# Row order of the packed query and key tiles, and the step at which two loads are issued, in a cross-attention kernel

## The edit

The row of slot s and dimension d in `qpack` and `kpack` was 16 s + d and is now 6 d + s: each pack writes every sixth of 96 partitions in place of 16 adjacent ones. The queries and the keys change alike, so a matmul over the 96 rows sums the same products. The number of DMAs, their bytes and their sources stay. Next, ScalarE issues the load of the inputs of pair i+2 (768 KB) at step 2 in place of step 6, and the loads of the values of pair i at step 3 in place of step 7.

```diff
             def pack_keys(p, c):
                 need(sp, k_low, 3 * (p // 2) + c + 1)
                 for s in range(SLOTS):
-                    sp.dma_start(kpack[p % 2][D * s:D * (s + 1), 8 * c:8 * c + 8, :],
+                    sp.dma_start(kpack[p % 2][s:R_QK:SLOTS, 8 * c:8 * c + 8, :],
                                  kp01[:, c, K_PART[s], TOK2 * p:TOK2 * (p + 1)]).then_inc(d_kp[c], 16)
 
             def pack_queries(p, c, slots=range(SLOTS)):
                 need(sp, q_low, 3 * p + c + 1)
                 for s in slots:
-                    rows = slice(D * s, D * (s + 1))
+                    rows = slice(s, R_QK, SLOTS)
...
-                        act.dma_start(kpack[p % 2][D * s:D * (s + 1), 16:20, TOK * e:TOK * (e + 1)],
+                        act.dma_start(kpack[p % 2][s:R_QK:SLOTS, 16:20, TOK * e:TOK * (e + 1)],
                                       kp2[64 * e:64 * (e + 1), K_PART[s], TOK * p:TOK * (p + 1)]).then_inc(d_kp[2], 16)
...
-                    if i + 2 < PAIRS and s == 6:
+                    if i + 2 < PAIRS and s == 2:
                         load_queries(i + 2)
-                    if cur and i >= 2 and s == 7:
+                    if cur and i >= 2 and s == 3:
                         load_values(i)
```

## The computation

```python
q = hidden_states @ Wq                      # (16, 256, 320)
k_text, v_text = text @ Wk, text @ Wv       # 77 text tokens
logits = jnp.einsum('bhqd,bhkd->bhqk', q_h, k_h) * scale
text_out = softmax(logits) @ v_h            # per head
scores = jnp.einsum('bhqd,bhkd->bhqk', q_h, ip_k_h) * scale
text_probs = softmax(jnp.einsum('bqc,bkc->bqk', q, k_text) * scale)
sem = jnp.einsum('bqc,bnc->bqn', text_probs @ text, ip) * scale
ip_probs = softmax(scores + 0.5 * sem[:, None]) * spatial_mask[None, None, :, None]
ip_out = ip_probs @ ip_v_h
out = (text_out + ip_out) @ Wout + bout + hidden_states
```

## The kernel as it stood

| what | before |
|---|---|
| device time, median of 3 runs | 470.89 us |
| profiled execution: its own time / its span | 469.18 us / 466.2 us |
| TensorE (PE) busy | 414.0 us, 89% of the span |
| VectorE (DVE), ScalarE (ACT), GpSimd (POOL) busy | 195.7, 200.5, 124.7 us |
| DMA queue q1 / q10, share of 16 engines' span | 48.9% / 17.2% |
| moved by DMA | 70.30 MB in 65541 packets, mean 151 GB/s |
| mean granted TensorE clock, share of full speed | 0.969 |
| chain that ended last: PE / DMA / SyncE's queue / POOL | 60% / 11% / 10% / 5% |

### Profiler output for the unedited kernel

How to read it: one execution, slowest core, us unless ns; L and a number is a source line. 1 busy time by engine, 2 the same in 40 slices (tenths; PEclk the granted TensorE clock), 3 DMA queues, 4 the chain that set the end, 5 groups by cost and what they waited for, 6 DMA issues and landing times.

```text
span 466.2 us, 11046 instructions
## 1 busy us (share of the span) xinstructions
PE 414.0 (89%) x4488; PEld 264.8 (57%) x4488; DVE 195.7 (42%) x357; ACT 200.5 (43%) x373; POOL 124.7 (27%) x131
## 2 busy tenths in 40 slices
PE   7889999999899769986999799979988986987984
PEld 2789697776465356645654565456535653544542
DVE  0223342223367136723573466246644573471211
ACT  1424432222457235723473456244744552555460
POOL 0314331000200380117020803080317032323225
PEclk9999999999999979997999899989999997999999
DMA  8999584443519943994299449945993898235123
GB/s 304 317 230 133 146 132 80 179 163 134 144 42 205 154 103 72 223 170 144 63 226 179 143 83 222 187 117 97 236 190 90 122 181 174 72 104 187 46 103 135
DMA packets 65541, 70.30 MB, mean 151 GB/s; under 512 B 27010, under 2 KB 53794, under 8 KB 65354
## 3 DMA queue, kind: packets, MB, share of 16 engines
q1 hardware_dynamic: 48500, 46.95, 48.9%
q10 hardware_dynamic: 16992, 22.66, 17.2%
HBM read 25.01 MB, written 10.16 MB: 75 GB/s over the span
## 4 chain that ended last, share of the span: by engine, by line
PE 60%; DMA 11%; SPq 10%; POOL 5%; issue 4%; DVE 4%; ACT 3%; ACTq 2%; POOLq 0%; DVEq 0%
DMA space<-space 11%; PE SQ L468 7%; PE PJ L552 6%; PE ST L495 5%; PE NZ L515 5%; PE NU L530 5%; SPq L240 4%; PE PJ L425 4%; SPq L232 4%; PE ST L501 4%; PE NU L410 4%; PE NZ L410 4%; PE ST L367 3%; PE SQ L472 2%; PE PJ L333 2%
## 5 line engine op out<-in xcount | busy, mean ns | idle before, releaser
L895 DVE TENSOR_REDUCE m_neg<-SQ 128x8 f32<-128x616 f32 (+1 forms) x160 | 97.5, 651 | 82.5 <-PE SQ L472 82.3
L752 ACT ACTIVATE space<-ST 120x512 f32<-120x512 f32 x160 | 86.6, 594 | 58.0 <-PE ST L501 57.5
L1004 POOL TENSOR_TENSOR space<-space,mask_sb 128x512 f32<-128x512 f32 (+1 forms) x24 | 26.2, 1092 | 228.0 <-DMA space<-space 228.0
L495 PE MATMUL ST<-qpack,kpack 101*128 101x256 bf16 x320 | 49.8, 276 | 14.8 <-issue 12.3
L468 PEld LDWEIGHTS SQ<-kpack,qpack 96*128 96x128 bf16 x640 | 42.2, 99 | 33.4 <-issue 19.9
L468 PE MATMUL SQ<-kpack,qpack 96*128 96x120 bf16 x640 | 55.3, 220 | 4.6 <-DVE m_neg L895 4.2
L848 DVE SCALAR_TENSOR_TENSOR q_rest<-PJ,q 128x512 f32<-128x512 f32 (+1 forms) x24 | 14.3, 602 | 71.6 <-ACT q L713 54.5
L515 PE MATMUL NZ<-space,cfs 120*32 120x256 f32 x640 | 41.7, 380 | 2.1 <-ACT space L752 2.1
L495 PEld LDWEIGHTS ST<-qpack,kpack 101*128 101x128 bf16 x320 | 28.2, 99 | 26.1 <-issue 17.5
L530 PE MATMUL NU<-space,v_sb 120*32 120x256 f32 x640 | 41.7, 380 | 0.0
L552 PE MATMUL PJ<-wout_sb,space 64*128 64x320 f32 x280 | 41.5, 439 | 0.0
(11 more groups left out here) (73 smaller groups left out, 517.8 us busy)
## 6 DMA issues: line engine op xcount, KB each, us to landing
qpack<-q SPq DMA_DIRECT2D x96, 128.0 KB, 5.3
space<-space SPq DMA_DIRECT2D x32, 256.0 KB, 6.7
kpack<-kp SPq DMA_DIRECT2D x96, 60.0 KB, 3.3
xT_sb<-xT ACTq DMA_DIRECT2D x7, 768.0 KB, 7.0
space<-xr SPq DMA_DIRECT2D x8, 640.0 KB, 4.0
out<-space SPq DMA_DIRECT2D x7, 640.0 KB, 9.3
v_sb<-vt_d ACTq DMA_DIRECT2D x16, 192.5 KB
qpack<-q SPq DMA_DIRECT2D x96, 32.0 KB, 4.9
```

The lines of the kernel that those rows point to most:

```text
L495: pe.matmul(ST[u][:, S * j:S * (j + 1)], kflat[p % 2][:, at:at + P], qpack[p % 2][:, h, S * u:S * (u + 1)], start=(j == 0), stop=False, sk ...
L752: act.activation(pt[s % 4][u], ST[u][0:TOK, :], ACT.Exp).then_inc(exped, 1)
L895: done = dve.tensor_reduce(there, b[:, :, :, t0:t1], AX_X, ALU.max, negate=True)
```

## A guess before measuring

TensorE, busy 414.0 of 466.2 us, was taken to bound the kernel, leaving its idle time to gain. The terms 11 + 7 - 2 + 1.5 gave about 17.5 us, so 453 us, between 441 and 467.

## Measured

New time over old: 0.9516, so faster.

The changed kernel took 446.82 us (median, 444.17 to 453.9) against 470.08 us: a ratio of 0.9516, 95% interval 0.9398 to 0.9634. The first execution of it that was profiled (453.9 us) was in a slower state that some executions of a kernel fall into, and ratios are of the others alone. So the profile shown here is of the whole change timed once more beside the experiments: 445.43 us (443.44 to 446.77) against 471.51, ratio 0.947 (0.9408 to 0.9533); its profiled execution took 445.88 us, span 444.1 us.

The account below looks back on a forecast made before the run.

Parts of the forecast that it names:

- credit to the moved loads: In the full DMA stretch: taking out about 1.07 MB of loads lets the regroup copy land 4.4 to 6.5 us earlier.
- The strongest way to the other side: Early load delays packs beginning at the fourth step, second wait is latency; gain near 4 us, 467 us; no own chance.
- wait before the next pair's logits: TensorE's idle time before the next pair's logits at iteration start: most of 13.6 us comes back, 11 us in the sum.
- wait at the first softmax step: TensorE's idle time at each iteration's first softmax step: a bit over half of 12.3 us comes back, 7 us.
- waits that appear instead: Shorter waits that appear in place of those saved, place not named: 2 us taken off the gain.
- clock that no longer falls: Clock no longer falling to 0.66 behind the idle time: gain of 1 to 2 us, 1.5 in the sum.

## Afterwards

### Why the time was right and the cause was not

**The main cause.** The row order. A pack writes 16 rows, and with these spread over every sixth of 96 partitions in place of 16 adjacent ones, the same packets of the packing queue take 56 ns on average in place of 75. With the row order alone and both loads at their old steps the kernel took 447.7 us, 0.9546 of before (0.9437 to 0.9655), against 0.947 (0.9408 to 0.9533) for the whole change. The queue's share of the DMA engines fell from 48.9% to 38.1% with no byte less. At the end of each iteration GpSimd waits for an SBUF-to-SBUF copy of finished numerators, issued behind the packs; with the row order alone it had it 5.0 us after its issue on average, in place of 9.5. GpSimd is then mostly done with the mask work before it has to make the next queries' lowest parts. TensorE waited 2.5 us for them in place of 13.6, and 2.0 us in place of 12.3 at the first softmax step.

**What it is about the order.** Not the width of 96: with every second of 32 partitions the packets took 57 ns and the ratio was 0.9586. What the two orders share, by the port map in the Trainium skill (SBUF — State Buffer, Door 1), is at most two rows of a pack on one port, where adjacent rows put four on each of four. The measurements agree with the map; the port is the explanation that fits and was not itself observed, and that no two rows of a pack are adjacent any more fits them too.

**The step that failed: credit to the moved loads.** The forecast took 1.07 MB of loads out of the stretch where the DMA engines were full, let the copy come 4.4 to 6.5 us earlier for it, and made that the source of its main terms. The row order it called unpriced. (The bytes were counted too low: 768 KB of inputs and 2 x 192.5 + 120 + 80 + 27.5 = 612.5 KB of values are 1.38 MB. The store that it put ahead of the copy was issued behind it, at 249.90 against 247.50 us.) An earlier copy was the right way to the gain: in the whole change it came 5.1 us earlier on average (4.4 us after its issue in place of 9.5). But 4.5 us of that came with the row order alone. That the sum met the measured time is luck in this respect: a cause that was given no price did the work of the one that was priced, at about its size.

Moved alone, the loads made the kernel slower, 477.5 us and a ratio of 1.0146 (1.0072 to 1.022). The two waits at the boundary did shrink (13.6 to 4.1 and 12.3 to 4.7 us), and four of five copies came 1.9 to 2.0 us after their issue. But the small packs of the last four heads' keys, issued behind the loads on the same queue, came too late, and TensorE waited 18.3 us for them; how far this stall itself made room for the copies is not separated. With those packs issued ahead of the loads the kernel took 457.6 and 459.6 us, so with adjacent rows the early loads are worth about 11 us on these two runs; the copy came 2.2 us earlier, and most of the gain was at the first softmax step (12.3 to 4.5 us). So the term was too large for the loads where nothing stands in their way, and it left out who is issued behind them.

**The strongest way to the other side** was that the early load collides with the packs around it. It was a real effect, felt by other packs than the ones named: not those that begin at the fourth step on SyncE's queue, but the last keys' packs on ScalarE's own. The shorter packets, as it seems, hide it in the whole change, where TensorE's matmuls wait 0.4 us for those keys. On top of the new row order the moved loads brought 447.7 to 445.4 us, inside the intervals of both: whether they gain anything there stays open.

**The terms, by spans of the profiled executions (466.2 to 444.1 us, 22.1 us).**

| term | forecast | measured |
|---|---|---|
| wait before the next pair's logits | 11 | 13.6 - 1.7 = 11.9 |
| wait at the first softmax step | 7 | 12.3 - 2.1 = 10.2 |
| waits that appear instead | -2 | 4.2 - 10.6 = -6.4 |
| clock that no longer falls | 1.5 | 414.0 - 408.1 = 5.9 |
| sum | 17.5 | 21.6 |

The waits to be saved were the right ones, because they were read from TensorE's own waits and not from the DMA's total. Three sizes were off and in part cancel, which is luck again: the second wait gave 3.2 us more, the clock 4.4 us more, and the waits that appeared took 4.4 us more. The clock term is the drop in TensorE's busy time, most of it in one place: the 384 logit matmuls alone went from 19.9 to 14.9 us busy, because four of their groups of 48 had run in 2.88 to 3.28 us right after idle times of 2.08 to 3.62 us, and now take 1.86. Of the waits that appeared, 6.8 us are a single one (4.3 us with the row order alone), in the last full iteration, which has no queries of a next pair to compute. There the load of the residual inputs was issued at 371.08 us, GpSimd's bias sums on it began at 377.60, VectorE stood idle at the output sums that need them, which come before the next row maxima in its program, and TensorE waited for those maxima. Timeline of the whole change at that place:

```profile
371.08 0.47 SPq L299 DMA_DIRECT2D space<-xr  x1
...
377.60 3.31 POOL L1012 TENSOR_TENSOR space<-space,bias_sb 128x320 f32<-128x320 f32 x4 [8.93 <-DMA space<-xr]
378.49 0.49 DVE L922 TENSOR_TENSOR space<-PJ,space 128x320 f32<-128x320 f32 x1 [8.32 <-POOL space L1012]
...
381.80 0.58 PE L468 MATMUL SQ<-kpack,qpack 96*128 96x120 bf16 x4 [6.79 <-DVE m_neg L895]
```

### What to carry to other kernels

Where a DMA writes few partitions, look at its packets' mean time (share times span times engines over packets), and spread its rows over a wider range of partitions when the order of rows is free, as it is for the summed rows of a matmul as long as both operands change alike. Compare the DMA share for the same traffic: the two fullest stretches stood at 1.10 and 1.08 with 241 and 165 GB/s, and with the new row order alone at 0.86 and 0.95 with 245 and 193. Here making the packets shorter gained 24 us, while moving bytes elsewhere in time gained about 11 at best, on two runs, and lost 6 where needed packs stood behind the loads. Before a large load is issued earlier, list what is issued behind it on the same queue and who needs that soon.

### What was not expected of the hardware

- A step of 2 over 32 partitions gave as much as a step of 6 over 96: 57 and 56 ns for a packet of the packing queue, 75 ns for adjacent rows. The packs are only part of that queue; what their own packets took was not looked at.
- Packets of the other queue gained a little too: q10, whose loads did not change, took 0.172 x 466.2 x 16 / 16992 = 76 ns a packet before and 0.166 x 446.4 x 16 / 16992 = 70 ns with the new rows alone. Its packs of the last keys have the new rows as well, and which of its packets gained was not looked at.
- An idle time of 2.1 to 3.6 us on TensorE was followed four times by matmuls at the lower clock, costing 1.0 to 1.4 us each (2.88 to 3.28 us for what takes 1.86), and once, after 2.29 us, it was not (1.85 us). With the row order alone an idle time of 2.10 us was not followed by it either (1.85 us).
